# Four graph layers on four graphs per core: another order of turns on every engine, and other PSUM banks

## The edit

The four lists are replaced. Every operation stays, with its operands and its semaphores; what differs is the order on every engine and the bank of most turns of TensorE. The diff is cut to parts of the beginning and of the end of each list:

```diff
 VECTOR = """
-    stats0:0 aggr0:0 adj_lo norm0:0 adj_t_lo bias_lo h0_lo:0 stats0:1 stats0:2 aggr0:1 aggr0:2 stats0:3 power0_lo
...
-    state:2.4 nbias_t1:0 rh:3.3 power2_lo inv_t0:0 x2:2 values_t0:0 kept:3.3 lift:3.3 inv_t1:0 state:3.3 values_t1:0
-    stats2:2 spread:1 square:1 aggr2:2 ht_lo:3.4 variance:1 x3:0 stats3:0 shift:1 m_lo:3.4 scores_t1:1 aggr3:0
...
-    values_t0:3 inv_t1:3 values_t1:3 result:1 h3_lo:2 x3:3 stats3:3 aggr3:3 h3_lo:3 result:2 result:3
+    stats0:0 aggr0:0 norm0:0 h0_lo:0 adj_lo adj_t_lo stats0:1 aggr0:1 bias_lo stats0:2 power0_lo stats0:3 aggr0:2
...
+    m_lo:3.3 inv_t0:0 stats2:1 values_t0:0 aggr2:1 inv_t1:0 rh:2.4 power2_lo rh:3.3 kept:2.4 lift:2.4 values_t1:0
+    state:2.4 kept:3.3 lift:3.3 x2:2 state:3.3 stats2:2 spread:1 aggr2:2 square:1 x3:0 ht_lo:3.4 stats3:0 variance:1
...
+    result:2 h3_lo:3 result:3
 """
 SCALAR = """
-    warm adj_hi adj_t_hi bias_hi h0_hi:0 h0_turned:0 power0_hi hops0_a:0 h0_hi:1 h0_hi:2 power1_hi hops0_b:0
...
-    weights_t0:0 weights_t1:0 z_gate:3.3 cand:3.3 h2:1 state_hi:3.4 ht_hi:3.4 tanh:0 m_hi:3.4 r_gate:3.4 h2:2
...
-    h3_turned:2 hop_b:2 hop_c:2 hop_a:2 h3_hi:3 h3_turned:3 hop_b:3 hop_a:3 hop_c:3
+    warm h0_hi:0 adj_hi adj_t_hi h0_turned:0 bias_hi power0_hi hops0_a:0 power1_hi hops0_b:0 h0_hi:1 h0_turned:1
...
+    weights_t1:0 power2_hi r_gate:3.3 z_gate:2.4 cand:2.4 z_gate:3.3 cand:3.3 h2:1 tanh:0 state_hi:3.4 ht_hi:3.4
...
+    weights_t1:3 h3_hi:2 h3_turned:2 tanh:3 hop_b:2 hop_c:2 hop_a:2 h3_hi:3 h3_turned:3 hop_a:3 hop_b:3 hop_c:3
 """
 TENSOR = """
-    wake@0 power0@1 turn0:0@2 power0_rest hop0_a:0@3 hop0_a_low:0 out0:0@4 power1@5 hop0_b:0@6 turn0:1@7 hop0_a:1@0
-    hop0_b:1@2 out0_hops:0 turn0:2@3 hop0_a:2@1 hop0_a_low:1 out0:1@6 hop0_a_low:2 out0_hops:1 hop0_b:2@7 out0:2@5
...
-    adj_low:3.3 w34:2.4 back:1@3 u5:2.4 w4:3.3 power2@0 w4_low:3.3 w5:3.3@1 w34:3.3 back:2@7 u5:3.3 turn2:1@2
-    attend_t0:0@5 column:1@3 turn:3.4@4 attend_t1:0 row:1@0 var:1@7 adj:3.4@6 adj_low:3.4 u3:3.4@1 w4:3.4 w4_low:3.4
...
-    attend_t0:3@1 out3_c:1 attend_t1:3 turn3:2@7 hop3_a:2@3 hop3_b:2@5 hop3_c:2@6 hop3_a_low:2 out3:2@4 out3_b:2
-    out3_a:2 out3_c:2 turn3:3@0 hop3_a:3@2 hop3_b:3@1 out3:3@7 hop3_a_low:3 hop3_c:3@5 out3_b:3 out3_a:3 out3_c:3
+    wake@0 turn0:0@7 power0@6 hop0_a:0@7 power0_rest hop0_a_low:0 power1@5 hop0_b:0@6 out0:0@7 turn0:1@4 out0_hops:0
+    out0:1@4 hop0_b:1@5 hop0_b:2@7 hop0_a:1@6 hop0_a_low:1 turn0:2@7 hop0_a:2@5 out0_hops:1 hop0_a_low:2 out0:2@7
...
+    adj_low:3.3 back:1@1 w4_low:2.4 power2@3 w5:3.3@7 w4:3.3 w4_low:3.3 w34:2.4 u5:2.4 attend_t0:0@1 w34:3.3 u5:3.3
+    turn2:1@5 attend_t1:0 back:2@4 column:1@5 turn:3.4@4 row:1@5 adj:3.4@1 var:1@7 adj_low:3.4 u3:3.4@4 w4:3.4
...
+    out3_b:1 out3_a:1 out3_c:1 attend_t0:3@6 turn3:2@1 attend_t1:3 hop3_a:2@7 hop3_b:2@1 hop3_c:2@6 hop3_a_low:2
+    out3:2@1 out3_b:2 out3_a:2 out3_c:2 turn3:3@7 hop3_a:3@6 hop3_a_low:3 hop3_b:3@7 hop3_c:3@6 out3:3@7 out3_a:3
+    out3_b:3 out3_c:3
 """
 POOL = """
-    pick var_eps0:0 rstd0:0 cheb0 var_eps0:1 var_eps0:2 rstd0:1 rstd0:2 gate_sums var_eps0:3 weights3 rstd0:3
...
-    x2_half:2 state_lo:3.4 minus_mean2:2 var_eps2:2 rs:1 rstd2:2 norm2:2 var_eps3:0 minus_mean3:0 rstd3:0 norm3:0 rs:2
...
+    pick var_eps0:0 rstd0:0 var_eps0:1 rstd0:1 cheb0 var_eps0:2 var_eps0:3 rstd0:2 gate_sums weights3 var_eps1:0
...
+    x2_half:2 state_lo:3.4 var_eps2:2 minus_mean2:2 rstd2:2 rs:1 norm2:2 var_eps3:0 minus_mean3:0 rstd3:0 norm3:0
...
```

More of the change, by code:

```diff
@@ L56 @@
-    kept:2.3 m_lo:3.2 spread:0 square:0 lift:2.3 ht_lo:1.4 state:2.3 rh:3.2 variance:0 m_lo:1.4 ht_lo:2.4 shift:0
-    kept:3.2 lift:3.2 scores_t0:0 rh:1.4 state:3.2 m_lo:2.4 kept:1.4 leaky_t0:0 scores_t1:0 lift:1.4 ht_lo:3.3
-    state:1.4 rh:2.4 top_t0:0 leaky_t1:0 m_lo:3.3 x2:1 kept:2.4 stats2:1 lift:2.4 aggr2:1 nbias_t0:0 top_t1:0
-    state:2.4 nbias_t1:0 rh:3.3 power2_lo inv_t0:0 x2:2 values_t0:0 kept:3.3 lift:3.3 inv_t1:0 state:3.3 values_t1:0
-    stats2:2 spread:1 square:1 aggr2:2 ht_lo:3.4 variance:1 x3:0 stats3:0 shift:1 m_lo:3.4 scores_t1:1 aggr3:0
@@ L61 @@
[L61 to L65, removed]
@@ L66 @@
-    values_t0:3 inv_t1:3 values_t1:3 result:1 h3_lo:2 x3:3 stats3:3 aggr3:3 h3_lo:3 result:2 result:3
+    stats0:0 aggr0:0 norm0:0 h0_lo:0 adj_lo adj_t_lo stats0:1 aggr0:1 bias_lo stats0:2 power0_lo stats0:3 aggr0:2
+    aggr0:3 norm0:1 power1_lo norm0:2 h0_lo:1 x1:0 h0_lo:2 stats1:0 aggr1:0 gate_lo x1:1 norm0:3 stats1:1 norm1:0
+    h0_lo:3 aggr1:1 x1:2 ht_lo:0.0 stats1:2 norm1:1 aggr1:2 m_lo:0.0 ht_lo:1.0 norm1:2 rh:0.0 ht_lo:2.0 m_lo:1.0
+    kept:0.0 lift:0.0 state:0.0 ht_lo:0.1 m_lo:2.0 rh:1.0 m_lo:0.1 kept:1.0 lift:1.0 state:1.0 rh:0.1 rh:2.0
@@ new lines @@
+    kept:0.1 lift:0.1 kept:2.0 state:0.1 x1:3 ht_lo:1.1 stats1:3 aggr1:3 ht_lo:0.2 m_lo:1.1 lift:2.0 norm1:3
+    state:2.0 m_lo:0.2 ht_lo:3.0 rh:1.1 ht_lo:2.1 rh:0.2 kept:1.1 lift:1.1 kept:0.2 state:1.1 m_lo:2.1 lift:0.2
+    state:0.2 m_lo:3.0 ht_lo:1.2 rh:2.1 ht_lo:0.3 m_lo:0.3 m_lo:1.2 lift:2.1 kept:2.1 rh:0.3 state:2.1 rh:3.0
+    kept:0.3 lift:0.3 ht_lo:2.2 state:0.3 lift:3.0 rh:1.2 kept:3.0 state:3.0 ht_lo:0.4 kept:1.2 m_lo:2.2 lift:1.2
+    ht_lo:3.1 state:1.2 m_lo:0.4 rh:2.2 ht_lo:1.3 kept:2.2 rh:0.4 lift:2.2 m_lo:3.1 state:2.2 kept:0.4 lift:0.4
@@ new lines @@
+    state:0.4 ht_lo:2.3 m_lo:1.3 x2:0 stats2:0 rh:3.1 aggr2:0 m_lo:2.3 kept:3.1 rh:1.3 lift:3.1 state:3.1 kept:1.3
+    rh:2.3 lift:1.3 ht_lo:3.2 state:1.3 kept:2.3 lift:2.3 state:2.3 m_lo:3.2 ht_lo:1.4 spread:0 square:0 rh:3.2
+    variance:0 m_lo:1.4 ht_lo:2.4 kept:3.2 shift:0 scores_t0:0 lift:3.2 leaky_t0:0 state:3.2 rh:1.4 top_t0:0
+    scores_t1:0 kept:1.4 m_lo:2.4 lift:1.4 ht_lo:3.3 state:1.4 leaky_t1:0 nbias_t0:0 top_t1:0 x2:1 nbias_t1:0
+    m_lo:3.3 inv_t0:0 stats2:1 values_t0:0 aggr2:1 inv_t1:0 rh:2.4 power2_lo rh:3.3 kept:2.4 lift:2.4 values_t1:0
@@ new lines @@
+    state:2.4 kept:3.3 lift:3.3 x2:2 state:3.3 stats2:2 spread:1 aggr2:2 square:1 x3:0 ht_lo:3.4 stats3:0 variance:1
+    aggr3:0 m_lo:3.4 shift:1 scores_t0:1 scores_t1:1 leaky_t0:1 rh:3.4 top_t0:1 leaky_t1:1 kept:3.4 nbias_t0:1
+    top_t1:1 lift:3.4 nbias_t1:1 spread:2 state:3.4 square:2 h3_lo:0 x2:3 variance:2 inv_t1:1 inv_t0:1 stats2:3
+    values_t0:1 aggr2:3 values_t1:1 shift:2 scores_t0:2 scores_t1:2 leaky_t0:2 leaky_t1:2 top_t0:2 x3:1 nbias_t0:2
+    stats3:1 top_t1:2 aggr3:1 nbias_t1:2 inv_t0:2 values_t0:2 spread:3 square:3 inv_t1:2 result:0 values_t1:2
@@ L67 @@
+    variance:3 h3_lo:1 shift:3 x3:2 scores_t0:3 stats3:2 leaky_t0:3 scores_t1:3 top_t0:3 aggr3:2 nbias_t0:3
+    leaky_t1:3 top_t1:3 nbias_t1:3 inv_t0:3 values_t0:3 result:1 inv_t1:3 values_t1:3 h3_lo:2 x3:3 stats3:3 aggr3:3
+    result:2 h3_lo:3 result:3
 """
 SCALAR = """
-    warm adj_hi adj_t_hi bias_hi h0_hi:0 h0_turned:0 power0_hi hops0_a:0 h0_hi:1 h0_hi:2 power1_hi hops0_b:0
-    h0_turned:1 hops0_b:1 gate_hi h0_turned:2 hops0_a:1 hops0_a:2 h0_hi:3 hops0_b:2 h1_hi:0 state0:0 state_hi:0.0
@@ L71 @@
[L71 to L80, removed]
@@ L81 @@
-    m_hi:2.4 z_gate:1.4 state_hi:3.3 cand:1.4 ht_hi:3.3 r_gate:2.4 m_hi:3.3 z_gate:2.4 cand:2.4 power2_hi r_gate:3.3
-    weights_t0:0 weights_t1:0 z_gate:3.3 cand:3.3 h2:1 state_hi:3.4 ht_hi:3.4 tanh:0 m_hi:3.4 r_gate:3.4 h2:2
-    z_gate:3.4 cand:3.4 h3_hi:0 weights_t0:1 weights_t1:1 h3_turned:0 hop_c:0 tanh:1 hop_a:0 hop_b:0 h2:3 weights_t0:2
-    weights_t1:2 h3_hi:1 h3_turned:1 tanh:2 hop_b:1 weights_t0:3 hop_a:1 hop_c:1 weights_t1:3 h3_hi:2 tanh:3
-    h3_turned:2 hop_b:2 hop_c:2 hop_a:2 h3_hi:3 h3_turned:3 hop_b:3 hop_a:3 hop_c:3
+    warm h0_hi:0 adj_hi adj_t_hi h0_turned:0 bias_hi power0_hi hops0_a:0 power1_hi hops0_b:0 h0_hi:1 h0_turned:1
@@ new lines @@
+    h0_hi:2 gate_hi hops0_b:1 hops0_b:2 hops0_a:1 h0_turned:2 hops0_a:2 h0_hi:3 h1_hi:0 state0:0 hops0_a:3
+    state_hi:0.0 h0_turned:3 m_hi:0.0 h1_hi:1 hops0_b:3 state0:1 state_hi:1.0 r_gate:0.0 h1_hi:2 m_hi:1.0 z_gate:0.0
+    cand:0.0 state_hi:0.1 ht_hi:0.1 m_hi:2.0 r_gate:1.0 state0:2 state_hi:2.0 m_hi:0.1 z_gate:1.0 cand:1.0
+    r_gate:0.1 r_gate:2.0 state_hi:1.1 z_gate:0.1 cand:0.1 z_gate:2.0 ht_hi:1.1 state_hi:0.2 ht_hi:0.2 m_hi:1.1
+    cand:2.0 m_hi:0.2 h1_hi:3 r_gate:1.1 state0:3 ht_hi:2.1 state_hi:3.0 r_gate:0.2 z_gate:1.1 state_hi:2.1 cand:1.1
@@ new lines @@
+    z_gate:0.2 m_hi:2.1 cand:0.2 state_hi:1.2 m_hi:3.0 ht_hi:1.2 state_hi:0.3 r_gate:2.1 ht_hi:0.3 cand:2.1 m_hi:0.3
+    m_hi:1.2 z_gate:2.1 r_gate:0.3 r_gate:3.0 z_gate:0.3 state_hi:2.2 cand:0.3 ht_hi:2.2 z_gate:3.0 cand:3.0
+    r_gate:1.2 state_hi:0.4 ht_hi:0.4 z_gate:1.2 state_hi:3.1 m_hi:2.2 cand:1.2 ht_hi:3.1 m_hi:0.4 state_hi:1.3
+    r_gate:2.2 ht_hi:1.3 z_gate:2.2 r_gate:0.4 cand:2.2 m_hi:3.1 z_gate:0.4 cand:0.4 state_hi:2.3 ht_hi:2.3 m_hi:1.3
+    r_gate:3.1 m_hi:2.3 z_gate:3.1 r_gate:1.3 cand:3.1 z_gate:1.3 r_gate:2.3 state_hi:3.2 cand:1.3 ht_hi:3.2
@@ new lines @@
+    z_gate:2.3 cand:2.3 h2:0 state_hi:1.4 m_hi:3.2 ht_hi:1.4 state_hi:2.4 r_gate:3.2 m_hi:1.4 ht_hi:2.4 z_gate:3.2
```

(35 more changed lines are left out.)

16 lines of the change are left out of this document (10 added, 6 removed).

## The computation

```
adj: 256 x 256, x: 32 graphs x 256 nodes x 128 features, everything fp32
h = relu(layernorm(x));  x += relu([h, A'h, (2A'A'-1)h, the same hops again] @ Theta + bias)   # layer 0, A' = adj.T
h = relu(layernorm(x));  x += five gated steps, each:                                          # layer 1
    m = adj @ h
    z = sigmoid([m, m] @ w3.T + b + h @ u3.T);  r = sigmoid([m, m] @ w4.T + b + h @ u3.T)
    c = tanh([m, m] @ w5.T + b + (r * h) @ u5.T);  h = (1 - z) * h + z * c
h = relu(layernorm(x));  x += sigmoid(softmax(leaky(normalised(s_i + s_j) * adj + adj)) @ h)   # layer 2
h = relu(layernorm(x));  x += sum over hops 0..3 of adj^k @ h @ W_k                            # layer 3
```

## Where the time went without the edit

| | |
|---|---|
| median of 3 runs | 124.45 us (124.07 to 124.97) |
| profiled execution, span of its slowest core (core 6) | 123.8 us |
| spans of the 8 cores | 120.5 to 123.8 us |
| TensorE busy (93% of the span) | 114.5 us |
| VectorE busy (74%) | 91.9 us |
| ScalarE busy (59%) | 73.2 us |
| GpSimd busy (41%) | 51.2 us |
| TensorE's share of the chain of waits that ended last | 69% |

### Profiler output for the unedited kernel

How to read it: one execution, slowest core, us unless ns; L and a number is a source line. 1 busy time by engine, 2 the same in 40 slices (tenths; PEclk the granted TensorE clock), 3 DMA queues, 4 the chain that set the end, 5 groups by cost and what they waited for, 6 DMA issues and landing times.

```text
span 123.8 us, 2650 instructions; the slowest of 8 cores (120.5 to 123.8 us)
## 1 busy us (share of the span) xinstructions
PE 114.5 (93%) x838; PEld 107.1 (87%) x838; DVE 91.9 (74%) x299; ACT 73.2 (59%) x197; POOL 51.2 (41%) x109
## 2 busy tenths in 40 slices
...
DMA packets 3497, 3.09 MB, mean 25 GB/s; under 512 B 507, under 2 KB 3100, under 8 KB 3484
## 3 DMA queue, kind: packets, MB, share of 16 engines
...
## 4 chain that ended last, share of the span: by engine, by line
PE 69%; issue 8%; DVE 7%; POOL 6%; DMA 4%; ACT 4%; SPq 0%; POOLq 0%; ACTq 0%; DVEq 0%
PE psum L744 14%; PE psum L757 9%; PE psum L762 7%; PE psum L763 7%; PE psum L751 6%; PE psum L767 6%; PE psum L737 6%; PE psum L905 6%; PE psum L777 4%; DMA adj_nat<-adj 4%; POOL rstd L345 2%; POOL y L360 2%; PE psum L949 2%; PE psum L842 1%; DVE state L491 1%
## 5 line engine op out<-in xcount | busy, mean ns | idle before, releaser
L367 POOL TENSOR_TENSOR state_lo<-state,state_hi 128x256 fp32r<-128x256 f32 x20 | 15.3, 766 | 30.4 <-ACT state_hi L649 30.3
L762 PE MATMUL psum<-m_hi,gate_hi 128*128 128x256 f32 x60 | 18.9, 318 | 0.7 <-ACT r_gate L662 0.6
L763 PE MATMUL psum<-m_hi,gate_lo 128*128 128x256 f32 x60 | 16.7, 280 | 0.0
L767 PE MATMUL psum<-m_lo,gate_hi 128*128 128x256 f32 x60 | 16.5, 287 | 0.0
L762 PEld LDWEIGHTS psum<-m_hi,gate_hi 128*128 128x128 f32 x60 | 11.3, 189 | 1.3 <-ACT r_gate L662 0.8
L905 PE MATMUL psum<-rh,gate_u 128*128 128x256 f32 x40 | 12.2, 387 | 0.0
L345 POOL TENSOR_TENSOR rstd<-var_eps,minus_half 128x2 f32<-128x2 f32 x16 | 11.5, 718 | 0.5
L657 ACT ACTIVATE m_hi<-psum 128x256 fp32r<-128x256 f32 x20 | 7.5, 382 | 6.9 <-PE psum L751 6.8
L763 PEld LDWEIGHTS psum<-m_hi,gate_lo 128*128 128x128 f32 x60 | 11.3, 189 | 0.1
L666 ACT ACTIVATE z_gate<-psum,gate_b 128x256 f32<-128x256 f32 x20 | 9.4, 472 | 3.0 <-PE psum L767 2.9
L473 DVE SCALAR_TENSOR_TENSOR rh<-r_gate,state 128x256 f32<-128x256 f32 x20 | 9.2, 461 | 2.6 <-ACT r_gate L662 2.5
...
## 6 DMA issues: line engine op xcount, KB each, us to landing
...
```

The costliest lines, as they stand in the source:

```text
L367: pool.tensor_tensor(state_lo[g], state[g], state_hi[g].bitcast(F32), ALU.subtract).then_inc(state_lo_set, 1)
L762: pe.matmul(out, gate_hi[:, which, :], v_hi, start=start, stop=False, skip_group_check=True)
L763: return pe.matmul(out, gate_lo[:, which, :], v_hi, start=False, stop=False, skip_group_check=True)
L767: return pe.matmul(out, gate_hi[:, which, :], v_lo, start=False, stop=False, skip_group_check=True)
```

## Forecast, written ahead of the run

TensorE was taken to bound the kernel through the middle; 124.45 - 0.7 (start) - 0.4 (clock) = about 123.3 us, between 121.0 and 125.6.

## On the chip

New time over old: 1.013, so slower.

| | before | after |
|---|---|---|
| median time | 124.64 us (4 runs, 124.07 to 124.97) | 126.97 us (4 runs, 125.72 to 127.61) |
| ratio, 95% interval | | 1.013 (1.0073 to 1.0187) |
| profiled execution: span of the slowest core | 123.8 us | 125.8 us |
| span of the core that ended first, clock 1.000 | 120.5 us | 122.1 us |
| TensorE busy on the page | 114.5 us | 114.0 us |

The account below looks back on a forecast made before the run.

Parts of the forecast that it names:

- The step that failed: Middle, 25 to 80 us: TensorE busy 54.68 us; another order saves nothing, loses only where a turn now waits.
- the two terms that were counted: Start: earlier first tile, -0.7 us; start and tail: less low clock on the slowest core, -0.4 us.
- The banks: Middle: new banks mostly reused where the data already force the same wait; no time was put on it.
- The start: First tile's turns ahead of the matrix's halves fill TensorE's idle time: net gain 0.4 to 0.8 us, should last.
- The delay of the matrix: Start: `h0_hi:0` delays `adj_hi` by perhaps 0.3 us, set against the start's gain.
- The end: Graph 3's last step, attention and normalisations still hang on GpSimd; the order there hardly differs.
- The clock: Start and tail with less idle time spare the slowest core part of its low-clock loss, on average perhaps 0.4 us.
- the strongest way to a slower time: Ahead of layer 3: later `state:3.3` idles TensorE longer, draws the low clock on every core; about 125.8 us.
- the bad case: Low clock on every core after a later `state:3.3`, about 125.8 us; slower by over 1% had chance 0.19.

## Review

### Why the kernel became slower, where it was forecast to gain

**The outcome and its cause.** The kernel took 126.97 us instead of 124.64, a ratio of 1.013 (1.0073 to 1.0187). The main cause is the order of the turns in the part where TensorE is saturated: with the changed order and every turn's bank given anew, so that it is the longest free one (rested banks), the time was as long, a ratio of 1.0131 (1.0084 to 1.0178). The old order with tighter banks than those of the change cost 0.25% (0.03 to 0.46). In the 55 us from 25 to 80, TensorE was busy for 54.62 us before and for 53.36 after, on cores at full clock, and with the new order and rested banks for 53.36 as well. It waits for operands which the other engines, VectorE and GpSimd in the waits that were followed, now bring a few tenths of a microsecond late. Little behind absorbs that, because TensorE has no spare time there. Measured by when TensorE had done the same share of its matmul work, it fell behind the old order by 2.6 us between 24 and 79 us.

**The step that failed.** The prediction said that TensorE is busy 54.68 of 55 us in the middle, so that another order can save nothing there and can lose only where a turn now waits; of that it looked at the banks alone, and put the term at nothing. The first half was right: nothing was saved. But a saturated engine is where an order can only lose, and the other engines' new orders were not gone through. The busy share of 99% stood in the page because the old order just fed TensorE in time. With `rh:0.0` moved behind `norm1:2` on VectorE, one product of TensorE started 0.71 us after the matmul ahead of it instead of 0.12, and this inversion stood in the new list to be read. The longest wait, on a normalised tile of graph 0 that GpSimd makes, grew from 0.15 to 0.69 us; GpSimd took 2.70 us instead of 2.01 for that tile and its scale, beside a row of VectorE's operations. The omitted term was +2.6 us on a full-clock core; the two terms that were counted, -0.7 and -0.4, were smaller than that together.

**The banks.** The prediction held that the new banks are mostly reused where the data force the same wait. The traces bear that out. From 24 us to the last matmuls TensorE falls behind the old order by 2.89 us with the changed banks and by 2.73 with rested ones, so they are worth about 0.16 us.

**The start.** The prediction expected that the new lists, with the first tile ahead of the matrix's halves, gain 0.4 to 0.8 us and that this lasts, as TensorE is saturated behind it. With the new order for the first 18 us alone, a full-clock core was 0.43 us ahead at 24 us and 0.38 at the end: what a start gains does last. The mean span of all cores fell by 0.4 us too, from 122.3 to 121.9. On the time of the slowest core the ratio was 0.9981 (0.9947 to 1.0016), which cannot be told from 1. A single core says little of the size: two full-clock cores of one kernel with the old start stood at +0.63 and -0.61 us at 24 us, since the matrix arrives at other times on each core. By the same token the 1.23 us by which the compared core of the changed kernel was ahead at 24 us are no measure of its start. What was lost from 24 to 79 us hardly depended on it: 2.6 us on that core, and 2.5 with the new order and rested banks on one that was 0.76 ahead.

**The delay of the matrix.** The prediction allowed 0.3 us for `adj_hi` behind `h0_hi:0`. After, `adj_nat_hi` started 0.3 to 0.4 us behind `h0_hi` on all eight cores. The first product waited for `adj_tr_hi`, as before, and started at 7.77 us instead of 7.43 (medians of the eight cores; the landing of the loads is in this too). The size fits.

**The end.** The prediction said that the order at the end hardly differs. With the old order up to 84 us and the new one behind it, the time was 1.0018 (0.9974 to 1.0062) of that before. In the traces of that kernel's full-clock cores the new end costs about 0.8 us; in the whole new order only 0.3 us are added behind 79 us. That makes it a small miss beside the 2.6 us.

**The clock.** The prediction hoped for 0.4 us, as a start and a tail with less idle time would spare the slowest core part of its low clock, and it named the low clock on every core as the strongest way to a slower time. The second did not come. Before, the mean granted clock over all cores was 0.980, after 0.990, and the time was lost on cores at full clock as well: they took 121.1 us before (median of 9) and 122.6 after (11). The first did come in part, at the tail. In the four profiled executions with the old order at the end, 25 of 32 cores fell to the low level between 89 and 102 us; in the four with the new one, 9 of 32. With the new end alone, full-clock cores fell back by 0.8 us and the mean span of all cores rose by 0.1, which fits the clock giving back about what the new end's waits cost. Why the low level came less often was not tested. At the start it came about as often, on 5 of 8 cores before and 4 of 8 after. The slowest core of the profiled execution after lost its time at the start, shown here for the three microseconds from 9 on, at the lower of its two levels (1.2 of 2.4 GHz, a granted clock of 0.50), after TensorE had been idle for 2.09 us ahead of its first product:

```profile
9.00:12.00 3.00, 3.00 (x16) 3.00 (x16) 1.50 (x7) 0.00 (x0) 2.12 (x4) 0.50 0.75 241
```

The price forecast for the bad case, 125.8 us, came near the result for another reason.

**How sure the parts are.** The orders were replaced piece by piece. The spans are means over all eight cores and over the executions that the ratio uses:

| what was changed | ratio of the times | mean span of the cores against before |
|---|---|---|
| new order up to 18 us | 0.9981 (0.9947 to 1.0016) | -0.4 us |
| new order up to 35 us | 1.0049 (1.0003 to 1.0095) | +0.7 us |
| new order from 84 us on | 1.0018 (0.9974 to 1.0062) | +0.1 us |
| whole new order, rested banks | 1.0131 (1.0084 to 1.0178) | +1.7 us |
| the same, `rh:0.0` put back | 1.0156 (1.0106 to 1.0206) | +1.9 us |

So some 0.7%, or 1.1 us, belong to 18 to 35 us (with the seam between the orders, where the spliced order loses 0.3 us more than the whole new one), and some 0.6%, or 0.8 us, are left for 35 to 84 us. The latter was not run alone, it is what remains, and with intervals of about half a per cent the split is rough. Which turns cost it is open. The one inversion that was put back, `rh:0.0` ahead of `norm1:2`, gave nothing that the time shows. Its product started 0.33 us after the matmul ahead instead of 0.71, then the transpose of the state had to wait, and of 0.4 us gained 0.1 was left by 40 us. So the loss is shown to sit in the order, and this one turn is not its main part; no other turn was put back.

It is not that VectorE's operations are held up by GpSimd more often. On a full-clock core 14 of the 80 operations `kept`, `lifted`, `rh` and `state` took over 0.5 us before and 13 after, 4.0 and 4.1 us more in all than at 0.415 us each. GpSimd is held up more: its `rstd` and `y` add up to 19.4 us before and to 21.1 after. How much of that reached TensorE was followed in one wait only, the longest.

**Two points of reading.** From the start to 80 us TensorE was busy for 76.51 us before and for 76.56 after, although it was 1.4 us behind by then; in that time 578 matmul records began before, and 566 after:

```profile
0.00:80.00 80.00, 76.51 (x578) 72.12 (x578) 62.98 (x184) 53.51 (x140) 32.71 (x67) 1.00 0.11 31
```

```profile
0.00:80.00 80.00, 76.56 (x566) 71.79 (x567) 63.66 (x181) 52.37 (x137) 33.61 (x67) 1.00 0.11 31
```

The busy time of TensorE (the first number after the length) covers a short wait, because a matmul's end is modelled, and its listed length overlaps the matmuls that follow; the time of its weight loads (the second number) covers less of it and is 0.33 us shorter after. The Trainium skill, page "Trainium Kernel Development and Optimization", section "Best Practices", says to judge the distance from TensorE's limit by how busy its weight loads are and not by its matmuls' busy time, and these two rows agree in direction. The second point: the listed idle time understates a wait. The product with `rh:0.0` started 0.59 us later than without its wait, of which 0.43 was listed.
